# Attention loop of a two-layer kernel: rounds of four heads in place of two, with four score banks and four buffers for P

### What is the reference?

```python
x = x + tanh(g_xattn[0]) * L0_xattn(layernorm(x), ctx)     # 8 batches x 8 heads
x = x + tanh(g_ffn[0])   * L0_ffn(layernorm(x))            # scan over the 8 batches
x = x + tanh(g_xattn[1]) * L1_xattn(ctx, layernorm(x), mask)
x = x + tanh(g_ffn[1])   * L1_ffn(layernorm(x))            # router, 32 experts, shared expert

def L0_xattn(x, context):
    q, k, v = x @ Wq, context @ Wk, context @ Wv            # split in 8 heads of 64
    attn = softmax(einsum('bhid,bhjd->bhij', q, k) * 64 ** -0.5)
    return einsum('bhij,bhjd->bhid', attn, v) @ Wo + bo

def L0_ffn step(c, xt):
    ft = sigmoid(xt @ wf.T + c @ uf.T + bf)
    it = sigmoid(xt @ wi.T + c @ ui.T + bi)
    gt = tanh(xt @ wc.T + c @ uc.T + bc)
    c = ft * c + it * gt
```

### What was edited?

A round is now two pairs of heads. Its order on TensorE is: transposes of two heads, jobs, transposes of the other two, jobs, scores of the next four heads, values of these four, jobs. Scores have four banks (2, 3, 0, 1); only bank 6 is kept for jobs, and jobs ahead of the scores or behind the values also use the scores' banks while those are free, for which `Jobs` now gets a bank for every entry and knows the exponentials too. P and its transpose have four buffers each; the room comes from `oT0`, now in `spare`, and `P1last`, which goes. ScalarE and VectorE follow the same order, and the small steps of VectorE (statistics, bias, cell) are put at other places of the round.

```diff
-        P = sb("P", [S, 3, 512])
-        PTs = sb("PTs", [128, 2, 4 * S])
+        P = sb("P", [S, 4, 512])
+        PTs = sb("PTs", [128, 4, LT * S])
...
-        oT0 = sb("oT0", [128, 4 * S], F, early)
+        oT0 = spare[:, 0, 0:4 * S]
...
+        def around0(d, place):
+            b, h = divmod(d, 2)
             n = b + 1
+            if h:
+                jobs = [("x1", b - 1), ("v", n, 0)], [("gf", b - 1)], [("gi", b - 1), ("k", n, 2), ("v", n, 1), ("k", n, 3), ("ot", b)]
+            elif b % 2:
+                jobs = [("xt", n)], [("v", b, 2)], [("wo", b - 1), ("q", n, 0), ("gc", b - 2), ("k", n, 0), ("k", n, 1)]
             else:
+                jobs = [("q", b, 1)], [("v", b, 2), ("wo", b - 1)], [("gc", b - 2), ("k", n, 0), ("k", n, 1)]
...
+        SCORES, OTHER = [2, 3, 0, 1], 6
...
+            for d in range(2 * NB):
+                ahead = around0(d, 0) + around0(d, 1)
+                seq += jobs(ahead, {1: [OTHER], 2: [SCORES[0], OTHER], 3: [SCORES[0], SCORES[2], OTHER]}[len(ahead)])
+                if d + 1 < 2 * NB:
+                    seq += scores(d + 1)
+                seq += jobs(around0(d, 2), [OTHER] + SCORES)
...
             def turn(g):
                 pe.wait_ge(expd, g + 1)
+                if g % 4 >= 2:
+                    pt_wait(g - 2)
...
             def score0(p):
...
+                empty(("s", 2 * p))
+                empty(("s", 2 * p + 1))
...
-            for p in range(HEADS0 // 2):
-                turn(2 * p)
-                turn(2 * p + 1)
-                for key in around0(p, 0):
+            for d in range(2 * NB):
+                turn(4 * d)
+                turn(4 * d + 1)
+                for key in around0(d, 0):
                     beside(key)
-                if p + 1 < HEADS0 // 2:
-                    score0(p + 1)
-                values0(p)
-                for key in around0(p, 1):
+                turn(4 * d + 2)
+                turn(4 * d + 3)
+                for key in around0(d, 1):
+                    beside(key)
+                if d + 1 < 2 * NB:
+                    score0(2 * d + 2)
+                    score0(2 * d + 3)
+                values0(2 * d)
+                values0(2 * d + 1)
+                for key in around0(d, 2):
                     beside(key)
...
             def exps(g):
                 act.wait_ge(maxed, g + 1)
-                if g >= 3:
-                    act.wait_ge(ptd, g - 2)
+                if g >= 4:
+                    act.wait_ge(ptd, g - 3)
...
             def turned(g):
                 act.wait_ge(ptd, g + 1)
-                if g >= 2:
-                    act.wait_ge(pvd, g - 1)
+                if g >= 4:
+                    act.wait_ge(pvd, g - 3)
```

More of the change, by code:

```diff
@@ L40, with __init__ @@
 class Jobs:
-    def __init__(self, first, ring, last, seq):
-        self.banks = first + [ring[n % len(ring)] for n in range(len(seq) - len(first) - len(last))] + last
+    def __init__(self, banks, seq):
+        self.banks, self.where, self.prior = banks, {}, {}
         self.at, self.count, self.high = {}, {}, {}
-        self.left = []
         self.total = {"act": 0, "dve": 0}
-        highs = 0
-        for n, (key, kind) in enumerate(seq):
+        last, jobs, highs = {}, 0, 0
+        for key, kind, at in seq:
+            self.where[key], self.prior[key] = at, last.get(at)
+            if kind == "exp":
+                last[at] = ("exp", key[1] + 1)
+                continue
+            jobs += 1
             eng = "act" if kind == "act" else "dve"
             self.total[eng] += 1
-            self.at[key] = n
-            self.count[key] = (eng, self.total[eng])
+            self.at[key] = jobs
+            self.count[key] = last[at] = (eng, self.total[eng])
             if kind == "both":
@@ L61, in __init__ @@
                 self.high[key] = highs
-            self.left.append(self.count[key])
     def bank(self, key):
-        return self.banks[self.at[key]]
+        return self.banks[self.where[key]]
     def done(self, key):
-        return self.at[key] + 1
+        return self.at[key]
     def emptied(self, key):
@@ L73, in before @@
     def before(self, key):
-        at = self.at[key]
-        same = [n for n in range(at) if self.banks[n] is self.banks[at]]
-        return self.left[same[-1]] if same else None
+        return self.prior[key]
 def build(nc, x, consts_in, ctx, ctx_t, mask, rows, w0, wo0, wffn, wlat, wctx, wo1, wrt, wmoe, ident_in, out):
@@ L119, in build @@
         RS = sb("RS", [S, 4, NB])
-        P = sb("P", [S, 3, 512])
-        PTs = sb("PTs", [128, 2, 4 * S])
+        P = sb("P", [S, 4, 512])
+        PTs = sb("PTs", [128, 4, LT * S])
+        PTw = [PTs[:, :, :].rearrange("p h n -> p (h n)")[:, i * 4 * S:(i + 1) * 4 * S] for i in range(2)]
         nmax = sb("nmax", [S, HEADS0 + H1])
@@ L191, in in_parts @@
             return [sb(f"{n}{i}", [128, KD, GROUP * 128], R, late) for n in ("wH", "wL")]
-        w_parts = [in_parts(0), in_parts(1)]
+        w_parts = [in_parts(1), in_parts(0)][::-1]
         w_raw += [sb(f"w_raw{i}", [128, 3 * PART], F, late) for i in (2, 3)]
@@ L205, in build @@
         qT1 = sb("qT1", [128, KD, S], F, late)
-        P1last = sb("P1last", [S, 512], F, late)
         PT1late = sb("PT1late", [128, 2, 4 * S], F, late)
-        P1 = [P[:, h, :] for h in range(H1 - 1)] + [P1last[:, :]]
-        PT1 = [PTs[:, h, :] for h in range(2)] + [PT1late[:, h, :] for h in range(2)]
+        P1 = [P[:, h, :] for h in range(H1)]
+        PT1 = PTw + [PT1late[:, h, :] for h in range(2)]
         o1T = sb("o1T", [128, KD, S], F, late)
@@ L255, in build @@
         ld_wd = [sem(f"ld_wd{g}") for g in range(5, NGROUPS)]
-        def around0(p, place):
-            b, c = divmod(p, H0 // 2)
+        def around0(d, place):
+            b, h = divmod(d, 2)
             n = b + 1
-            first = [[("v", b, 2)], [("xt", n), ("wo", b - 1)], [("v", n, 0), ("x1", b - 1)], [("k", n, 1)]]
-            if b % 2 == 0:
-                second = [[("k", b, 2), ("q", b, 1)], [("k", b, 3), ("gc", b - 2)], [("k", n, 0), ("gf", b - 1)]]
-            else:
[L267 to L277, removed]
@@ new lines, in around0 @@
+            if h:
+                jobs = [("x1", b - 1), ("v", n, 0)], [("gf", b - 1)], [("gi", b - 1), ("k", n, 2), ("v", n, 1), ("k", n, 3), ("ot", b)]
+            elif b % 2:
+                jobs = [("xt", n)], [("v", b, 2)], [("wo", b - 1), ("q", n, 0), ("gc", b - 2), ("k", n, 0), ("k", n, 1)]
+            else:
+                jobs = [("q", b, 1)], [("v", b, 2), ("wo", b - 1)], [("gc", b - 2), ("k", n, 0), ("k", n, 1)]
+            keys = [key for key in jobs[place] if 0 <= key[1] < NB]
@@ L278, in around0 @@
+            if d == 0 and place == 0:
+                keys.append(("k", 0, 3))
+            if b == 3 and place == 2:
+                keys += [("ct", 1), ("ct", 2)] if h else [("ct", 0)]
+            if d == 2 * NB - 2 and place == 2:
+                keys += [("kv", i) for i in range(LT)]
+            if d == 2 * NB - 1 and place:
+                keys = [("gf", b - 1), ("gi", b - 1)] if place == 1 else [("ot", b)]
             return keys
         BEFORE0 = [("xt", 0), ("k", 0, 0), ("q", 0, 0)]
-        FIRST0 = [("k", 0, 1), ("v", 0, 0), ("v", 0, 1)]
+        PAIR1 = ("k", 0, 1)
@@ L282, in build @@
+        FIRST0 = [("v", 0, 0), ("v", 0, 1), ("k", 0, 2)]
         AFTER0 = [("gc", NB - 2), ("kt", 0), ("kt", 1), ("wo", NB - 1), ("kt", 2)] + [(n, NB - 1) for n in ("x1", "gf", "gi", "gc")]
@@ L289, in left_by, with in_order, jobs, scores @@
             return "act" if key[0] in ("ot", "x1", "gf", "gi", "gc", "kv", "kt") else "both"
[L291 to L294, removed]
+        BIAS = {1: 0, 2: 1, 3: 2, 4: 3, 5: 4, 6: 5, 9: 6, 10: 7}
+        SCORES, OTHER = [2, 3, 0, 1], 6
+        def in_order():
+            def jobs(keys, banks):
+                return [(key, left_by(key), banks[i % len(banks)]) for i, key in enumerate(keys)]
+            def scores(d):
+                return [(("s", 4 * d + i), "exp", SCORES[i]) for i in range(4)]
+            seq = jobs(BEFORE0, [4, 5, 1]) + scores(0)[0:2] + jobs([PAIR1], [OTHER]) + scores(0)[2:4] + jobs(FIRST0, [4, 5, OTHER])
+            for d in range(2 * NB):
[4 more added lines that the diff above has]
+                seq += jobs(around0(d, 2), [OTHER] + SCORES)
+            return seq + jobs(AFTER0[:-3], [SCORES[2], SCORES[3], OTHER]) + jobs(AFTER0[-3:], [4, 5, 3])
+        J1 = Jobs(bank, in_order())
+        SBANK = [bank[i] for i in SCORES]
         SB1 = [bank[2], bank[3], bank[0], bank[1]]
@@ L355, in _ @@
                 load_ct(b)
-            sp.wait_ge(j1, J1.done(("k", NB - 1, H0 // 2 - 1)))
+            sp.wait_ge(j1, J1.done(("v", NB - 1, LT - 1)))
             for g in range(1, 3):
@@ L500, in _ @@
         def _(pe):
-            E1 = {"act": e1a, "dve": e1v}
+            E1 = {"act": e1a, "dve": e1v, "exp": expd}
             def empty(key):
@@ L538, in values0 @@
```

(130 more changed lines are left out.)

17 lines of the change are left out of this document (9 added, 8 removed).

### What does the profiler show before the change?

The page is one execution under the profiler, slowest core; times in us unless marked ns, Lnnn a source line. Parts: engine busy times, 40 slices in busy tenths (PEclk is TensorE's granted clock), DMA queues, the critical chain, the costliest instruction groups (busy, mean ns, idle before and its releaser), DMA issues.

```text
span 292.6 us, 5515 instructions; the slowest of 8 cores (288.8 to 292.6 us)
## 1 busy us (share of the span) xinstructions
PE 276.9 (95%) x2078; PEld 219.1 (75%) x2078; DVE 180.9 (62%) x425; ACT 147.2 (50%) x374; POOL 55.7 (19%) x73
## 2 busy tenths in 40 slices
PE   6888989999999999999999999998899988999996
PEld 2467668879888888987988888777875655777774
DVE  4467597557676864777555664447744465976740
ACT  2555645554564565455556364548442252847430
POOL 2270701200170400132040040036340200000000
PEclk9999999999999999999999999999997799999999
DMA  6989472010000001000000000029160058284200
GB/s 146 263 200 344 188 237 84 2 51 2 0 28 25 4 0 53 0 2 3 0 2 1 3 0 2 0 71 333 37 210 0 0 195 308 67 293 146 72 0 14
DMA packets 5763, 24.78 MB, mean 85 GB/s; under 512 B 885, under 2 KB 1314, under 8 KB 4458
## 3 DMA queue, kind: packets, MB, share of 16 engines
q1 hardware_dynamic: 5738, 24.44, 26.2%
HBM read 24.34 MB, written 0.10 MB: 84 GB/s over the span
## 4 chain that ended last, share of the span: by engine, by line
PE 79%; DVE 9%; issue 7%; ACT 3%; POOL 1%; POOLq 0%; DVEq 0%; ACTq 0%
PE bank L514 11%; PE bank L515 8%; PE bank L516 8%; PE bank L538 6%; PE bank L590 6%; PE bank L588 6%; PE bank L865 5%; PE bank L525 5%; PE bank L555 5%; PE bank L677 3%; DVE v L1183 2%; PE bank L628 2%; PE bank L627 2%; PE bank L616 2%; PE bank L617 2%
## 5 line engine op out<-in xcount | busy, mean ns | idle before, releaser
L919 ACT ACTIVATE P<-bank,nmax 100x361 f32<-100x361 f32 x64 | 35.5, 560 | 43.9 <-DVE nmax L1155 43.9
L387 POOL TENSOR_TENSOR RS<-MV,nhalf 100x1 f32<-100x1 f32 x18 | 10.2, 569 | 163.5 <-DVE MV L1116 157.3
L1155 DVE TENSOR_REDUCE nmax<-bank 100x1 f32<-100x361 f32 x64 | 31.0, 526 | 5.9 <-PE bank L555 5.8
L1161 DVE COPY PTs<-bank 128x300 f32<-128x300 f32 x32 | 14.9, 466 | 23.5 <-PE bank L525 22.3
L1123 DVE TENSOR_TENSOR kT0L<-bank,kT0H 128x362 fp32r<-128x362 f32 x32 | 17.1, 534 | 19.8 <-ACT kT0H L899 19.7
L1232 DVE TENSOR_TENSOR wL<-w_raw,wH 128x1024 fp32r<-128x1024 f32 x18 | 21.5, 1220 | 11.4 <-ACT wH L899 8.6
L538 PE MATMUL bank<-PTs,v 128*64 128x100 f32 (+1 forms) x384 | 23.6, 257 | 4.0 <-DVE PTs L1161 2.6
L538 PEld LDWEIGHTS bank<-PTs,v 128*64 128x64 f32 (+1 forms) x384 | 17.4, 136 | 12.7 <-issue 8.4
L590 PE MATMUL bank<-cell,WF 128*128 128x100 f32 x168 | 25.6, 275 | 0.0
L588 PE MATMUL bank<-xT,WF 128*128 128x100 f32 x168 | 25.3, 273 | 0.0
L525 PE MATMUL bank<-ident,P 100*128 100x100 f32 x192 | 22.6, 251 | 1.1 <-ACT P L919 0.9
(11 more groups left out here) (231 smaller groups left out, 648.8 us busy)
## 6 DMA issues: line engine op xcount, KB each, us to landing
w_raw<-in_wmoe SPq DMA_DIRECT2D x5, 1536.0 KB, 8.4
w_raw<-in_wmoe SPq DMA_DIRECT2D x4, 1024.0 KB, 10.4
cT<-in_ctx_t SPq DMA_DIRECT2D x8, 362.0 KB, 6.2
WF<-in_wffn SPq DMA_DIRECT2D x1, 2048.0 KB, 21.1
w_raw<-in_wmoe SPq DMA_DIRECT2D x4, 512.0 KB, 4.3
w_raw<-in_w SPq DMA_DIRECT2D x6, 256.0 KB, 6.8
Wlat<-in_wlat SPq DMA_DIRECT2D x1, 768.0 KB, 10.9
X<-in_x SPq DMA_DIRECT2D x1, 600.0 KB
```

The costliest lines, as they stand in the source:

```text
L919: act.activation(P[:, g % 3, 0:L], SBANK[g % AHEAD][0:S, 0:L], ACT.Exp, bias=nmax[:, g:g + 1], accum_out=esum[:, g:g + 1]).then_inc(expd, 1)
L1155: dve.tensor_reduce(nmax[:, g:g + 1], SBANK[g % AHEAD][0:S, 0:L], AX.X, ALU.max, negate=True).then_inc(maxed, 1)
```

### How long did it take before?

| | |
|---|---|
| time, median of 3 runs | 296.15 us (294.94 to 297.04) |
| the profiled execution | 294.55 us, span of the slowest core 292.6 us |
| spans of the 8 cores | 288.8 to 292.6 us |
| TensorE busy | 276.9 us, 95% |
| VectorE, ScalarE, GpSimd busy | 180.9, 147.2, 55.7 us |
| chain that ended last | PE 79%, DVE 9%, issue 7%, ACT 3%, POOL 1% |

### What was expected?

The prediction took TensorE to bound the attention loop: 296.15 us less 5.0 for fewer changes of matmul kind, plus 0.5 for new waits, about 291.5 us, range 287.5 to 296.0.

### Did it help?

The kernel now needs 9.2% more time.

The kernel became slower: 323.46 us, median of 4 runs (322.42 to 324.62), against 296.44 us before in the same comparison; the ratio is 1.092, 95% interval 1.086 to 1.098. That is 27.0 us more. Some executions of a kernel come out longer, with one core or the cores of one die at a lower clock (324.50 us beside 320.4, and 314.71 us beside 296.2, in the experiments); ratios and intervals leave them out.

The account below looks back on a forecast made before the run.

Parts of the forecast that it names:

- TensorE bounds the loop: Attention loop: TensorE busy 27.89 of 28 us, VectorE 18.75, ScalarE 14.87; only shortening TensorE's own sequence can count.
- Sixteen sets of changes of kind: Attention loop, TensorE: 16 of 32 sets of switches between full, scores and values matmuls go, 0.31 us each, saving 5.0 us.
- New waits: Attention loop: second transposes wait for bank copies, four maxima and exponentials run in a row; 0.5 us lost in all.
- The strongest other side: Attention loop: longer in-order copy rows on ScalarE and VectorE cost TensorE 9.6 us over 16 rounds; about 300.7 us.
- Start and tail: Start, bound by loads and splits, and the tail after the attention loop: each expected within 0.5 us.
- the unlikely case: Whole kernel: slower by over 1%, given a chance of 0.12.

### Why was the prediction wrong?

The main cause of the 27 us is the order of VectorE's work: the change put VectorE's small steps (layer norm statistics and norms, bias, splits of the context, the cell) at places where they stand ahead of copies and norms that TensorE needs next. TensorE, which in the middle of the loop had been busy for 27.89 of 28 us, then waited for VectorE, and its clock fell to half behind the waits. Edits of VectorE's order (one also moves a step of ScalarE), with TensorE's program, the banks and the buffers of the changed kernel kept, took the time from 323.5 us to 316.2 (the norms for the queries and for the cell ahead of the round's last jobs), 302.5 (the other small steps behind both copies of P) and 296.2 us (these steps behind the copy of the values too). The last, called the best ordered kernel below, is 1.000 of the kernel before, interval 0.996 to 1.004. Between the changed kernel and this one, with the same matmuls, TensorE's time in the loop that is not busy fell from 26.6 to 10.6 us (medians of the cores) and its busy time from 190.2 to 179.5 us: 16 us of waits, and 10.7 us of the same work at the lower clock.

- *TensorE bounds the loop, and only its own sequence counts.* This was right of the kernel before, and the root of the error. That VectorE was busy for only 18.75 of 28 us was read as room. But it works through its steps in order; what matters is whether a copy is done when TensorE comes to it, and the share of busy time does not say that. VectorE did no more work after the change (180.1 us busy against 180.9).
- *Sixteen sets of changes of kind go, 0.31 us each, 5.0 us in all.* Right in mechanism and size. At full clock two pairs' scores and values took 2.68 us in turn and 2.36 in the new order (medians of 74 and 99 rounds), 0.32 us a round, 5.1 in all. With scores and values of the two pairs put in turn again, on top of the early norms, the kernel took 320.4 us where it had taken 316.2; those 4.2 us also hold other waits and less time at half clock. The best ordered kernel had 271.8 us of TensorE busy on its slowest core against 276.9 before. TensorEngine Tiling of the Trainium skill, section "Key Properties", says that a change of the tiling mode drains TensorE, and one of tiles alone does not; by that rule the trace agrees: the second pair's first scores, in the same mode, came 0.16 us apart, the first pair's 0.24.
- *New waits, 0.5 us in all.* This is the step that failed. In the loop TensorE was not busy for 26.6 us where it had been 5.7 (medians of the cores), so the new waits are 20.9 us and not 0.5. On the slowest core, of the waits in the loop 16.2 us were for norms that the sum had no term for: the prediction priced the copies, maxima and exponentials, but did not follow the steps of VectorE that the diff moves, statistics and norms above all, and set them against TensorE's next need of each. The part of the change that orders VectorE shows them: a norm behind the split of the next context, at the very end of the round whose successor begins with it.
- *The clock.* The prediction had no term for it. The cores stood at 1.2 GHz for 27 us of the loop against 3.4. With matmuls whose results nobody uses put into most of the waits for the norms, that became 8.5 us and the kernel took 3.8 us less, though these matmuls' own work was added. On the slowest cores TensorE was busy for 282.5 us with the change and 271.8 in the best ordered kernel, at 2,078 matmuls in both: 10.7 us for the lower clock there too. TensorE: Matmul & The Clock Gate of the Trainium skill, section "What's actually happening", says that the lower rate is the default and activity lifts it; the trace agrees in that six transposes took 1.21 us behind a wait of 3.26 us, at a granted clock of 0.50, and 0.68 before it.
- *The strongest other side, queues in order that keep TensorE waiting 0.6 us a round, 300.7 us.* The right direction and nearly the right mechanism, but it priced the waits at 9.6 us where waits and clock together came to some 32 (27 us of loss and the 5 that were saved), it looked for them in the rows of copies and not in the norms, and it was held for the unlikely case.
- *Start and tail within 0.5 us.* The tail is (77.1 and 77.2 us); the start is not. The first transposes of P came 3.4 us later. Of this a key job and a pair of scores, 0.95 and 0.67 us, are work that moved out of the loop, and 1.2 us are a wait of that pair's scores for the split of its keys.

Why no 5 us of gain are left in the best ordered kernel: its loop takes 190.1 us against 191.1, no more than the work moved out of it. TensorE is busy for 179.5 us there against 185.4, but not busy for 10.6 against 5.7, so the waits that are still there take what the new order of scores and values saves (norm of the cell 2.1, copies of P 2.7, split of the queries' x 1.1 us and smaller ones). Some 2 us of the later start remain too, and the stage behind the loop is 1.2 us shorter (75.9 us). Whether these last 5 us of waits belong to the round of four itself, or a still better order would remove them, was not tried and stays open.

### What carries over to other kernels?

When a diff reorders the work of an engine that is a third idle, follow each moved step in that engine's queue and ask when the bounding engine needs the results behind it; once the bounding engine waits for a copy, each small step ahead of it can cost its full length. Where a loop has a gap in which the helper engine waits anyway (here ahead of the maxima), steps that nobody waits for belong there. One wait taken away can only show the next one behind the same queue: two edits here brought 7 us together, and the two that followed 20.

### What did the runs show that was not expected?

- A fix can leave the time unchanged through the clock. With the cell's norm ahead of the last key job, and not only the norms of the queries' x moved ahead, 5.6 us of waits went, and the kernel took 316.2 us after 316.3: other waits grew by part of it, so that TensorE was not busy for 3.5 us less in the loop, and the time at half clock went from 12 to 20.5 us (medians of the cores), so that it was busy for 4.0 us more.
- Single waits of at most 1.9 us, a few to a round, came with a fall of the clock: in that run no wait of TensorE in the loop was longer on the slowest core, and the granted clock still fell to 0.83 and 0.84 in stretches of 10 us.
- GpSimd's power of one element per partition, which a norm waits for, took 1.47 us at 101.3 us and 0.57 at 113.8 us. In the changed kernel three of the 18 took 1.40 to 1.47 us, on every core, and these are the three during which VectorE split the context (0.91 us). In the kernel before, and in the four kernels here in which no power meets this split, none took over 0.74 us; in the best ordered kernel two meet the split again and take 1.12 us. So the split ahead of the second norm cost more than its place in the queue: the norm started 0.44 us after the split's end, because the power was late as well.
